# Expert rows in whole and half blocks, and two even halves of tokens

## The diff under test

The halves become 16 and 16 tiles. In each half the experts' rows first go into 96 whole blocks of 128 rows; what is left goes into 128 blocks of 64 rows. A group is four whole blocks or eight half blocks, so each half has 24 groups of the first kind, then 16 of the second: 80 groups instead of 96. In the second kind every fetch brings 64 rows, gate and up run per half block on 64 columns, and the down product runs twice per 128 rows: once over all with the second expert's weights, and again over the first 64 rows with the first expert's. The table takes more steps, each token's place in `ys` needs a correction for rows that lie in half blocks, and the sort keys that pair places with weights take it into account. The router's row buffers go from 25 to 23.

```diff
-HALF = (14, 18)
+HALF = (16, 16)
...
-TILES = tuple(-(-(8 * n + E - 1) // GT) * GT for n in HALF)
-TMAX = max(TILES)
-NG = TILES[0] // GT
-NGG = sum(TILES) // GT
-NROW = 25
+SUB = P // 2
+NPAIRED = (16 * HT - E) // 2
+NSINGLE = -(-(16 * HT + E - 1 - 2 * NPAIRED) // (2 * GT)) * 2 * GT
+TMAX = NPAIRED + NSINGLE
+NGA, NGB = NPAIRED // GT, NSINGLE // (2 * GT)
+NG = NGA + NGB
+NGG = NHALF * NG
+ORDER = [(0, n) for n in range(NGA)] + [(1, n) for n in range(NGB)]
+NROW = 23
...
         def group_at(g):
-            return int(g >= NG), (g - NG if g >= NG else g) * GT
+            kind, n = ORDER[g % NG]
+            return g // NG, kind, NPAIRED * kind + GT * (1 + kind) * n, GT * (1 + kind)
...
-                    sp.dma_start(RAW[g % 2][:, q, :], xs[group_at(g)[0]][bass.ds(v[q], P), :]).then_inc(d_xr[g % 4], 16)
+                    if kind == 0:
+                        sp.dma_start(RAW[g % 2][:, q, :], xs[h][bass.ds(v[q], P), :]).then_inc(d_xr[g % 4], 16)
+                    else:
+                        for s in range(2):
+                            sp.dma_start(RAW[g % 2][s * SUB:(s + 1) * SUB, q, :], xs[h][bass.ds(v[2 * q + s], SUB), :]).then_inc(d_xr[g % 4], 16)
...
             def own_places(h):
-                own = P1[:, FROM[h]:FROM[h + 1], :]
-                dve.scalar_tensor_tensor(own, OFF[:, h:h + 1, :].to_broadcast([P, HALF[h], E]), float(P), own, ALU.mult, ALU.add).then_inc(M["ix"], 1)
+                for n in range(2):
+                    own, k = P1[:, FROM[h] + 8 * n:FROM[h] + 8 * n + 8, :], 8 * h + 4 * n
+                    if k:
+                        dve.wait_ge(M["ix"], k)
+                    dve.scalar_tensor_tensor(own, OFF[:, h:h + 1, :].to_broadcast([P, 8, E]), float(P), own, ALU.mult, ALU.add).then_inc(M["ix"], 1)
+                    dve.wait_ge(M["ix"], k + 1)
+                    dve.scalar_tensor_tensor(LATER, TEND[:, h:h + 1, :].to_broadcast([P, 8, E]), float(P), own, ALU.mult, ALU.is_lt).then_inc(M["ix"], 1)
+                    dve.wait_ge(M["ix"], k + 2)
+                    dve.tensor_tensor(LATER, LATER, DELTA[:, h:h + 1, :].to_broadcast([P, 8, E]), ALU.mult).then_inc(M["ix"], 1)
+                    dve.wait_ge(M["ix"], k + 3)
+                    dve.scalar_tensor_tensor(own, LATER, float(P), own, ALU.mult, ALU.add).then_inc(M["ix"], 1)
...
                 dve.scalar_tensor_tensor(EB, u, 0.0, rcv("eid").unsqueeze(1).to_broadcast([P, 2, E]), ALU.is_gt, ALU.mult).then_inc(M["key"], 1)
                 dve.wait_ge(M["key"], k + 1)
-                dve.scalar_tensor_tensor(KA, u, 0.125, EB, ALU.mult, ALU.add).then_inc(M["key"], 1)
+                dve.scalar_tensor_tensor(EB, P1[:, t:t + 2, :], float(NPAIRED * P), EB, ALU.is_gt, ALU.add).then_inc(M["key"], 1)
...
             def gate_up(g, q, v):
...
-                wx = RW[:, bass.ds(v[q], 1), :].rearrange("p a w -> p (a w)")
-                split(gub[j][:, q * P:(q + 1) * P], lambda a, w, k: wx[:, w * SW + k * P:w * SW + (k + 1) * P],
-                      lambda a, w, k: XTP[j][:, q, a * KT + k, :]).then_inc(M["gu"], 1)
+                parts = len(v) // GT
+                for s in range(parts):
+                    part = slice(s * P // parts, (s + 1) * P // parts)
+                    wx = RW[:, bass.ds(v[parts * q + s], 1), :].rearrange("p a w -> p (a w)")
+                    mm = split(gub[j][:, q * P + part.start:q * P + part.stop], lambda a, w, k: wx[:, w * SW + k * P:w * SW + (k + 1) * P],
+                               lambda a, w, k: XTP[j][:, q, a * KT + k, part])
+                mm.then_inc(M["gu"], 1)
...
-                    wx = RW[:, bass.ds(v[q], 1), KT * P:SW].rearrange("p a w -> p (a w)")
-                    o = yb[j][q // 2][:, q % 2, :]
-                    pe.matmul(o, IH[j][:, q, :], wx, start=True, stop=False)
-                    mm = pe.matmul(o, IL[j][:, q, :], wx, start=False, stop=True)
+                    parts = len(v) // GT
+                    wx = [RW[:, bass.ds(v[parts * q + s], 1), KT * P:SW].rearrange("p a w -> p (a w)") for s in range(parts)]
+                    for s in reversed(range(parts)):
+                        part = slice(0, (s + 1) * P // parts)
+                        o = yb[j][q // 2][part, q % 2, :]
+                        pe.matmul(o, IH[j][:, q, part], wx[s], start=True, stop=False)
+                        mm = pe.matmul(o, IL[j][:, q, part], wx[s], start=False, stop=True)
```

More of the change, by code:

```diff
@@ L115, in route_table @@
     put("ident", np.eye(P))
-    put("eid", np.broadcast_to(np.arange(E)[None, :] + 0.25, (P, E)))
+    put("eid", np.broadcast_to((np.arange(E)[None, :] + 0.25) / E, (P, E)))
     put("base", np.broadcast_to(np.arange(E)[None, :] * (RS // P) + 1, (P, E)))
@@ L139, in put @@
         t[:, a:z] = block
-    put("tix", np.arange(TMAX)[None, :])
-    put("t128", np.arange(TMAX)[None, :] * P + P)
-    put("thr", np.arange(HX)[None, :] * P)
+    paired, single = np.arange(NPAIRED), np.arange(NSINGLE)
+    put("tix", np.concatenate([paired, single])[None, :])
+    put("t128", np.concatenate([paired * P + P, single * SUB + P])[None, :])
+    put("thr", np.arange(2 * HT)[None, :] * SUB)
     put("ebase", np.minimum(np.arange(P), E - 1)[:, None] * RS + P)
@@ L230, in flamingo_block @@
     rs = sb("rs", [P, 4, 1])
-    arena_bytes = 52864
+    arena_bytes = 51 * 1024
     arena = sb("arena", [P, arena_bytes // 4])
@@ L308, in flamingo_block @@
     shared = carve([H])
-    cnt, ntw, endc, offc = (carve([NHALF]) for _ in range(4))
-    GTC, ntf, ntf128, padf, AT = carve([NHALF, HX]), carve([NHALF], F16), carve([NHALF], F16), carve([NHALF], F16), carve([NHALF, TMAX], F16)
+    cnt, ntw, npr, endc, offc, take, rest, gend, gstart = (carve([NHALF]) for _ in range(9))
+    GTC, AT = carve([NHALF, 2 * HT]), carve([NHALF, TMAX], F16)
+    nprf, takef, takef128, restf, restf64, half_rest, padf, padb = (carve([NHALF], F16) for _ in range(8))
     AB, OH = carve([NHALF, TMAX], F16), carve([NHALF, TMAX], F16)
@@ L323, in flamingo_block @@
     YS = [carve([GT, H]) for _ in range(2)]
+    later_at = used[0]
     P8, K8A = (carve([NT, 8]) for _ in range(2))
+    LATER = arena[:, later_at:later_at + 8 * E].rearrange("p (t e) -> p t e", e=E)
     K8B = P8
-    SUW = rsr[:, :, 0]
-    W8X = ver[:, 0:8 * (HALF[1] - 16), :].rearrange("p (t k) a -> p t (k a)", k=8)
+    SUW = carve([NT])
     EB = carve([2, E])
@@ L482, in flamingo_block @@
         FILLS = 16 * NHALF * (NPAIR - 1)
-        IX_DONE = NHALF + NT + 1
+        IX_OWN = 8 * NHALF
+        IX_DONE = IX_OWN + NT + 1
         ADDS = 8
@@ L487, in group_at, with group_rows, fetched @@
         def group_at(g):
-            return int(g >= NG), (g - NG if g >= NG else g) * GT
+            kind, n = ORDER[g % NG]
+            return g // NG, kind, NPAIRED * kind + GT * (1 + kind) * n, GT * (1 + kind)
+        def group_rows(g):
+            kind, n = ORDER[g % NG]
+            return (NGA * kind + n) * GT * P
+        def fetched(g):
+            return 16 * sum(group_at(i)[3] for i in range(g % 4, g + 1, 4))
         def half_of(t):
@@ L582, in rows @@
             def rows(g):
-                h, a = group_at(g)
-                _, v = nc.values_load_multi_w_load_instructions(TAB[0:1, h, 1, a:a + GT], engines=[sp.engine], min_val=0, max_val=XROWS - P,
+                h, kind, a, n = group_at(g)
+                _, v = nc.values_load_multi_w_load_instructions(TAB[0:1, h, 1, a:a + n], engines=[sp.engine], min_val=0, max_val=XROWS - P,
                                                                 skip_runtime_bounds_check_because="the table's rows all lie inside")
@@ L1307, in _ @@
             dve.wait_ge(R_["table"], NHALF)
+            dve.tensor_reduce(npr[0:E], GTC[0:E].rearrange("p h (n two) -> p h n two", two=2)[:, :, :, 1], AX.X, ALU.add).then_inc(R_["table"], 1)
             dve.tensor_reduce(ntw[0:E], GTC[0:E], AX.X, ALU.add).then_inc(R_["table"], 1)
             dve.wait_ge(R_["table"], NHALF + 1)
-            dve.tensor_copy(ntf[0:E], ntw[0:E]).then_inc(R_["table"], 1)
-            dve.tensor_scalar(ntf128[0:E], ntw[0:E], float(P), None, ALU.mult).then_inc(R_["table"], 1)
@@ L1312, in _ @@
-            dve.scalar_tensor_tensor(padf[0:E], ntw[0:E], float(P), cnt[0:E], ALU.mult, ALU.subtract).then_inc(R_["table"], 1)
+            dve.tensor_copy(nprf[0:E], npr[0:E]).then_inc(R_["table"], 1)
+            dve.wait_ge(R_["table"], NHALF + 2)
+            dve.scalar_tensor_tensor(padf[0:E], ntw[0:E], float(SUB), cnt[0:E], ALU.mult, ALU.subtract).then_inc(R_["table"], 1)
             dve.wait_ge(R_["est"], 1)
-            dve.tensor_copy(endc[0:E], bank[4][0:E, 0:NHALF]).then_inc(R_["table"], 1)
@@ L1315, in _ @@
-            dve.tensor_tensor(OFF, bank[5][:, 0:NHALF * E].rearrange("p (h e) -> p h e", h=NHALF), rcv("base").unsqueeze(1).to_broadcast([P, NHALF, E]),
-                              ALU.subtract).then_inc(R_["table"], 1)
```

(92 more changed lines are left out.)

50 lines of the change are left out of this document (24 added, 26 removed).

## What the kernel has to compute

```python
logits = x @ gate_w.T
topv, topi = jax.lax.top_k(logits, 8)                   # 64 experts
rw = softmax(topv)
W = zeros((N, 64)).at[arange(N)[:, None], topi].set(rw)
gu = einsum('nh,eih->nei', x, gu_w)                     # 256 -> 2 * 64 per expert
inter = silu(gu[..., :64]) * gu[..., 64:]
out = einsum('nei,ehi->nh', inter * W[:, :, None], dp_w)
out = out + sigmoid(x @ sh_gate1_w.T) * shared_expert(x)
```

## Where the time went without the edit

| what | value |
| --- | --- |
| median of 3 runs | 1613.3 us (1611.91 to 1618.64) |
| the profiled execution's own time | 1621.3 us |
| its span | 1619.5 us |
| TensorE matmul, weight load | 947.8 us, 669.1 us busy |
| VectorE | 1051.6 us busy |
| ScalarE, GpSimd | 699.4 us, 706.7 us busy |
| first transposes of expert rows, last | 601.9 us, 1124.4 us |
| scatters to `xs` | 209.8 to 605.8 us |
| gathers from `ys` | 802.9 to 1394.4 us |

### Profiler output for the unedited kernel

The page is one execution under the profiler, slowest core; times in us unless marked ns, Lnnn a source line. Parts: engine busy times, 40 slices in busy tenths (PEclk is TensorE's granted clock), DMA queues, the critical chain, the costliest instruction groups (busy, mean ns, idle before and its releaser), DMA issues. The chain is left out here.

```text
span 1619.5 us, 31305 instructions
## 1 busy us (share of the span) xinstructions
PE 947.8 (59%) x9384; PEld 669.1 (41%) x9394; DVE 1051.6 (65%) x2645; ACT 699.4 (43%) x1370; POOL 706.7 (44%) x800
## 2 busy tenths in 40 slices
PE   6799632101111217988846666766576667867676
PEld 3455321101111116777726555655344445542233
DVE  6799864202223326999835666667578666859898
ACT  4699732101111105666523443434344333551674
POOL 4577564766665570000141333241568666317000
PEclk9899955555555558999968787789679877989977
DMA  6977521222222236888846676676822222100011
GB/s 168 248 230 229 175 76 56 97 87 88 84 85 78 78 117 194 271 261 260 256 142 216 214 218 209 189 221 195 192 79 78 73 78 80 43 1 0 14 39 52
DMA packets 198114, 221.50 MB, mean 137 GB/s; under 512 B 44957, under 2 KB 176862, under 8 KB 197726
## 3 DMA queue, kind: packets, MB, share of 16 engines
q1 hardware_dynamic: 173406, 152.72, 31.2%
q0 software_dynamic: 24576, 67.14, 13.2%
HBM read 114.66 MB, written 105.12 MB: 136 GB/s over the span
## 5 line engine op out<-in xcount | busy, mean ns | idle before, releaser
L1745 PE MATMUL bank<-arena,region 128*128 128x128 f16 x2496 | 247.8, 240 | 51.1 <-issue 32.6
L1745 PEld LDWEIGHTS bank<-arena,region 128*128 (+1 forms) x2496 | 187.0, 108 | 71.1 <-issue 63.2
L767 POOL DMA_INDIRECT xs<-V x176 | 170.3, 967 | 94.3 <-issue 46.9
L1819 PE MATMUL bank<-arena 128*128 128x128 f16 x1536 | 167.2, 234 | 59.8 <-DMA arena<-xs 35.9
L1745 PE MATMUL bank<-arena 128*128 128x65 f16 x192 | 16.4, 243 | 254.7 <-ACT arena L881 205.4
L1471 DVE COPY arena<-bank 128x1024 f16<-128x1024 f16 x96 | 65.4, 681 | 140.2 <-remote 95.3
L1076 DVE TENSOR_REDUCE arena<-bank 128x8 f32<-128x512 f32 x192 | 123.4, 682 | 48.9 <-remote 28.2
L929 ACT COPY arena<-bank 128x1024 f16<-128x1024 f16 x96 | 96.6, 1006 | 103.8 <-remote 74.8
L1819 PEld LDWEIGHTS bank<-arena 128*128 128x128 f16 x1536 | 113.1, 106 | 65.1 <-DMA arena<-xs 40.2
L1246 DVE SCALAR_TENSOR_TENSOR x<-bank,arena,x 128x256 f32<-128x256 f32 x32 | 15.4, 482 | 188.7 <-remote 158.7
L814 ACT ACTIVATE arena<-bank 128x512 f32<-128x512 f32 x192 | 108.2, 606 | 59.0 <-PE bank L1629 35.0
(11 more groups left out here) (232 smaller groups left out, 2505.7 us busy)
## 6 DMA issues: line engine op xcount, KB each, us to landing
arena<-xs SPq DMA_DIRECT2D x384, 128.0 KB
ys<-arena SPq DMA_DIRECT2D x96, 512.0 KB
xs<-idx SPq DMA_DIRECT2D x52, 256.0 KB, 3.1
arena<-in_wpairs SPq DMA_DIRECT2D x32, 256.0 KB, 2.8
arena<-in_wpairs SPq DMA_DIRECT2D x64, 128.0 KB, 3.0
out<-arena SPq DMA_DIRECT2D x16, 256.0 KB, 2.2
xs<-idx SPq DMA_DIRECT2D x8, 384.0 KB, 3.5
xs<-V POOLq DMA_INDIRECT x176
```

What stands on the lines that cost most here:

```text
L767: pool.indirect_dma_start(xs[half_of(t)], bass.IndirectOffsetOnAxis(ap=at_row[:, t, n % 8:n % 8 + 1], axis=0), ROW[t % NROW], None).then_i ...
L1745: mm = pe.matmul(o, lhs(a, w, k), rhs(a, w, k), start=(n == 0), stop=(n == 3 * KT - 1))
L1819: mm = pe.transpose(tpm[q // 2][:, q % 2, m, :], RAW[g % 2][:, q, m * P:(m + 1) * P], rcv("ident"))
```

## Timing with the edit

New time over old: 1.0276, so slower.

The changed kernel takes 1662.2 us (median of 10 runs, 1654.15 to 1677.98) where the kernel before takes 1617.6 us beside it: the ratio is 1.0276, 95% interval 1.0237 to 1.0316. It is slower by some 45 us; 1582 had been forecast. The profiled execution took 1661.33 us with a span of 1659.5 us, against a span of 1619.5 us before.

A forecast was written before the change was run, and what follows sets the result against it. VectorE and DMA nearly full in the first half; nothing full in the second, TensorE on issue and data. Terms +10 +20 -43 -8 = -21, another -10, gave 1582 us, 1548 to 1614 in 8 of 10.

The forecast's parts named there:

- whole-block groups keep their price: Expert stage: 48 groups of whole blocks stay at their price, 4.1 us each in the first half.
- The price of a half-block group: Expert stage, 32 groups: gate and up 2.6 us, transposes 0.9, down products 1.8, together 5.3, with waits about 5.7 us.
- SyncE's four more fetches: Half-block groups: SyncE issues eight fetches instead of four, 2.1 us more, which just fits under TensorE's time.
- The 20 us for table, places and keys: Eight passes per half for the places instead of one of 1.08 us, more table and key steps: 20 us added.
- The second half: Expert groups beside the gathers: 328 us before, 285 after, from 190 us of groups plus some 95 of stalls.
- 95 us were forecast: Second half's stalls beside the gathers: some 95 us, expected to follow TensorE's nearly unchanged instruction count.
- The part behind the experts: The following attention, with 16 fewer gathers and sums and VectorE 0.65 busy: about 8 us less.
- The further 10 us: Gathers start later in the second half: another 10 us less.
- The strongest counter-case of the prediction: Where gathers run, fetch issue and denser sums stretch 64-row groups to 8 us: 37 us more, ending near 1620; slower 0.11.

## Afterwards

### Why the prediction was wrong

The main cause: a group of eight half blocks takes 7.0 us in the first half, where a group of four whole blocks takes 4.1. Thirty-two of the first kind replace 48 of the second, and at these prices that is no saving: 32 x 7.0 = 224 us against 48 x 4.1 = 197. Two engines hold a half-block group at nearly the same length, each by itself: TensorE, and the queue of SyncE that fetches its rows. With TensorE's extra work left out (one expert per 128 rows) the groups stayed 6.8 us apart and the kernel took 1629.7 us; with four fetches of whole blocks in place of eight halves they stayed 6.7 us apart and it took 1650.9 us; with both lighter they fell to 4.4 us, and the time to 1581.4 us, 0.976 of the kernel before. The change as made stands at 1.0276.

- **That whole-block groups keep their price** was nearly right: from the eleventh group on their copies lie in turn 3.43 and 5.04 us apart where the kernel before has 3.43 and 4.72, with VectorE full both times. The 0.3 us per two groups go with the eighth VectorE operation of the keys, where there were seven.
- **The price of a half-block group, forecast as 5.7 us, is the step that failed.** It was summed from TensorE's matmuls alone: 2.6 us for gate and up at 55 ns each, 0.9 for the transposes, 1.8 for the down products, and 0.4 of waits. One group measured 7.10 us: gate and up with the transposes 3.87, the down products 2.64, and 0.59 before the next down products, while its queue read eight table entries. For gate and up the sum priced the wrong thing. The matmuls of 64 columns didn't stay at 55 ns: in an undisturbed row they began 30 ns apart. In "TensorE: Matmul & The Clock Gate" the Trainium skill gives, under "Back-to-back issue gap", some 81 ns a matmul for a stream of loads and matmuls with 128 columns; it was 55 here, and the measurement decides. The down products took 2.64 us and not 1.8, since the operand that TensorE loads changes between 128 and 64 columns after every pair, and each change costs 0.1 us: put in an order that changes the shape once within a group, the last of sixteen began 1.77 us after the first, where it had been 2.43. In "TensorEngine Tiling (Array Packing)" the Trainium skill says, under "Key Properties", that a change of tiling mode drains TensorE; the 0.20 us at the change beside 0.11 elsewhere would agree, if a load of 64 columns is such a mode, which the trace doesn't tell.
- **That SyncE's four more fetches "just fit" failed as well.** They were priced at 0.52 us each, by the whole-block fetches. Eight fetches of 64 rows take 5.0 us, the store 0.53 where it took 0.38 beside whole-block fetches, and the reading of eight table entries another 0.5. So a group occupies the queue for 6.4 us from store to store at the least, and for 6.9 on average, with no pause between its instructions. This is why the other order of down products, which freed 0.7 us of TensorE in each group, left the groups 7.0 us apart.
- **The 20 us for table, places and keys** were less, as far as it can be read. From the first group's copy to the 23rd the changed kernel took 9.1 us longer. One set of eight passes for the places, which took some 5.8 us in place of one pass of 1.34, made 4.4 of them. The other set and the table lie before the first copy, which came 2.8 us later than in the kernel before; but it came between 628.6 and 636.4 us in the other kernels with even halves, in one of them without the new table, so their cost can't be told from the spread.
- **The second half was forecast as 285 us and took 347.** By the measured distances (an estimate from them) 16 half-block groups at 6.8 us in place of 5.7 make 18 us of the difference, and 24 whole-block groups at 4.6 in place of 4.1, with the sums beside them, make 12. The other 32 us are stalls of all engines beside the gathers: 95 us were forecast on the ground that they follow TensorE's instruction count, and about 128 came (28 once, 13 times 7.7, taken from the copies' distances). They come with the bursts of gathers, one for each tile that is summed: 14 tiles before, 16 after. A kernel with an eighth of the rows in each gather kept them (second half 348 us), and one with fewer matmuls kept them too. So taking away 12 groups took away no stall, and two more tiles brought two more. What in a burst stalls the engines stays open.
- **The part behind the experts** was forecast 8 us shorter and is 14.7 us shorter, with 16 fewer gathers beside the second attention. The even halves alone, in the kernel before, showed it as well (19.6 us), and paid for it in the first half: 1623.6 us, 0.998 of the kernel before. The further 10 us that a later start of the gathers was to bring don't show.

The strongest counter-case of the prediction, fetches and sums that stretch half-block groups to 8 us where gathers run, came nearest, and was too mild: in the second half nine of them, the stalls included, lay (1149.59 - 1052.20) / 9 = 10.8 us apart, and the three behind them, without stalls, some 6.8. It also looked for the fetches' cost only there, and it came in the first half, without any gather.

### What to carry to other kernels

Padding saved counts only if the smaller tile is really cheaper. Half the columns did make a matmul shorter, but twice the blocks needed twice the address instructions in TensorE's queue and twice the fetches in SyncE's, and these set the length. Price a new kind of group on each engine by itself, with the instructions that its queue runs between the visible ones; where two engines need the same length, lightening one shows little, and only an experiment that lightens both shows what was there. And count stalls by what they come with, here bursts of gathers, before expecting them to shrink with the work beside them.

### What the runs showed of the hardware that was not expected

- At a granted clock of 1.00, matmuls with 64 columns, each after a load of weights, began 30 ns apart in an undisturbed row and those with 128 columns 55 ns apart. Where each block's weights needed new addresses, the address instructions of TensorE's queue, at least 124 ns apart, set the pace of the 64-column matmuls instead: twelve began within some 0.8 us.
- A change between 128 and 64 columns of the loaded operand cost TensorE 0.1 us: 0.20 us between starts in place of 0.11.
- A fetch of 64 rows held SyncE's queue longer than one of 128 rows: the median of one issue was 468 ns against 333 ns in the changed kernel. The store of unchanged size beside them went from 382 to 533 ns, and stayed at 382 with four fetches of 128 rows.
- With each burst of eight indirect gathers the group beside it was stalled by 7.7 us, whether each gather moved 128 rows or 16. In the stall that was looked at, VectorE, ScalarE and SyncE started again within 0.2 us of one another.
